# Where the terms of a state-space sum are added: VectorE and PSUM, or accumulating DMAs into DRAM

## The edit

The sum over the states moves to DRAM. All four turned tiles of a step are scaled by ScalarE (`term`) into one of three SBUF buffers. GpSimd issues a DMA of 1 MB for each step that adds the buffer to one of two sums in DRAM (`add_up`), the first of a sum without adding; steps alternate between the two sums, and each add waits for the one before it in its sum. After each issue GpSimd writes one element and waits for that write. The skip term `D*u` starts one sum by a plain DMA (`skip_out`); at a unit's end both sums are read back (`y_in`) and added by TensorE while it turns them. The scans are cut to one block of 512 columns. The identity matmuls, the VectorE sums, `y` and their semaphores go. Two PSUM banks now hold turned tiles, the gate's tanh goes into buffers that exist anyway, all gates of a unit come before its turned sums, and the scheduler's durations and its choice among orders are adapted.

```diff
-KEPT = (0,)
-MIX_BANK, TURNED, DECAY_BANKS = 5, (2,), (6, 7)
-NDEC, NST, NB = len(DECAY_BANKS), 3, 3
+MIX_BANK, TURNED, DECAY_BANKS = 5, (2, 4), (6, 7)
+NDEC, NST, NB, NTERM = len(DECAY_BANKS), 3, 3, 3
+TERMS, SUMS = NS + 1, 2
+sum_of, sum_no = lambda m: (m + 1) % SUMS, lambda m: m // SUMS + 1
+term_of = lambda m: m // NS * TERMS + 1 + m % NS
...
     def fetch(m):
-        step("SP", 100, "b_fetch", m, after=[("POOL", "feed", m - NB, 1)] + [("SP", "b_out", m // NS)], lag=2300)
+        step("SP", 100, "b_fetch", m, after=[("POOL", "feed", m - NB, 1)] + [("SP", "b_out", m // NS)], lag=6500)
...
+            step("POOL", 950, "add_up", m, after=[("ACT", "term", m, UK - 1), ("POOL", "add_up", m - SUMS)] +
+                 [("SP", "skip_out", u)] * (n == 1), lag=11500)
...
+        y_rows = nc.dram_tensor("y_rows", (NU, SUMS, P, UK * DI), F32, kind="Internal").ap()
...
+                def y_in(u):
+                    sp.wait_ge(S["delta_done"], delta_no(min(u + 1, NU - 1)))
+                    for s in range(SUMS):
+                        sp.wait_ge(S[f"added_{s}"], 16 * NS // SUMS * (u + 1))
+                        sp.dma_start(y_back[s], y_rows[u, s].rearrange("p (k d) -> p k d", d=DI)).then_inc(S["y_in"], 16)
...
+                def add_up(m):
+                    u, n = divmod(m, NS)
+                    to, done = y_rows[u, sum_of(m)], S[f"added_{sum_of(m)}"]
+                    g.wait_ge(S["term_done"], UK * (m + 1))
+                    if sum_no(m) > 1:
+                        g.wait_ge(done, 16 * (sum_no(m) - 1))
+                    if n == 0:
+                        g.dma_start(to, flat(terms[:, term_of(m) % NTERM])).then_inc(done, 16)
+                    else:
+                        if n == 1:
+                            g.wait_ge(S["skipped"], 16 * (u + 1))
+                        g.dma_start(to, flat(terms[:, term_of(m) % NTERM]), accum_op=ALU.add).then_inc(done, 16)
+                    G.memset(even[:, :], 0.0).then_inc(S["pool_even"], 1)
+                    g.wait_ge(S["pool_even"], m + 1)
...
-                def accumulate(m, k):
+                def term(m, k):
                     u, n = divmod(m, NS)
...
+                    a.wait_ge(S["hT_ps"], UK * m + k + 1)
+                    if k == 0:
                         if n == 0:
                             a.wait_ge(*freed("turn_c", u))
+                        if term_of(m) >= NTERM:
+                            a.wait_ge(*landed(term_of(m) - NTERM))
+                    A.activation(terms[:, term_of(m) % NTERM, k, :], bank(TURNED[k % len(TURNED)]), ACT.Copy,
+                                 scale=csb[:, u % 2, k, NS + n:NS + n + 1]).then_inc(S["term_done"], 1)
...
                     for k in range(UK):
-                        last = T.transpose(mix_bank("turn_y", u, d)[:, k * P:(k + 1) * P], y[:, u % 2, k, d * P:(d + 1) * P], ident[:, :])
+                        for s in range(SUMS):
+                            last = T.matmul(mix_bank("turn_y", u, d)[:, k * P:(k + 1) * P], y_back[s][:, k, d * P:(d + 1) * P],
+                                            ident[:, :], start=(s == 0), stop=(s == SUMS - 1), is_transpose=True)
...
-                def scan(m, half):
-                    of = slice(half * ND // 2, (half + 1) * ND // 2)
-                    at = (ND * m + half * ND // 2) % NDEC
-                    v.wait_ge(S["decay_done"], ND * m + of.stop)
-                    v.wait_ge(S["drive_done"], 2 * m + half + 1)
-                    V.tensor_tensor_scan(flat(state[:, m % NST, of, :]), flat(decay[:, at:at + ND // 2, :]),
-                                         flat(state[:, m % NST, of, :]), 0.0, ALU.mult, ALU.add)\
-                        .then_inc(S["scan_done"], 1)
+                def scan(m, d):
+                    c = ND * m + d
+                    v.wait_ge(S["decay_done"], c + 1)
+                    v.wait_ge(S["drive_done"], 2 * m + d * 2 // ND + 1)
+                    V.tensor_tensor_scan(state[:, m % NST, d, :], decay[:, c % NDEC, :], state[:, m % NST, d, :], 0.0,
+                                         ALU.mult, ALU.add).then_inc(S["scan_done"], 1)
...
-                def accumulate(m, k):
-                    if k in KEPT:
-                        return
...
-                    V.scalar_tensor_tensor(y[:, u % 2, k, :], bank(TURNED[k % len(TURNED)]), csb[:, u % 2, k, NS + n:NS + n + 1],
-                                           y[:, u % 2, k, :], ALU.mult, ALU.add).then_inc(S["y_acc"], 1)
```

More of the change, by code:

```diff
@@ L81, in run @@
         return at
+PATIENCE_NS, ROUNDS = 40, 18
 HOP_NS = {("ACT", "ACT"): 50, ("ACT", "DVE"): 142, ("ACT", "PE"): 270, ("ACT", "POOL"): 218, ("ACT", "SP"): 145,
@@ L95 @@
 BY_SCALAR = [(which, u) for which, u in GROUPS if u > 0 and which != FFN2 or u + 1 < NU and which == FFN2]
-BY_VECTOR = [k for k in range(UK) if k not in KEPT]
 CHUNK = FF // 2
@@ L128, in step @@
         key = (engine, name, *args)
-        if engine == "POOL" and name != "load" or engine == "DVE" and (name in PORT_STEPS or PORT_PARTS.intersection(args)):
+        if engine == "POOL" and name not in ("load", "add_up") or engine == "DVE" and (name in PORT_STEPS or PORT_PARTS.intersection(args)):
             on_port.add(key)
@@ L256, in use @@
             same = engine == readers[-1][0] == last_use[1][0]
-            step(engine, ns, name, *args, after=[before], follows=last_use[1:] * same)
+            step(engine, ns, name, *args, after=[before, *also], follows=last_use[1:] * same)
             before = (engine, name, *args)
@@ L327, in mixer_end @@
     def mixer_end(u):
+        step("SP", 100, "y_in", u, after=[("POOL", "add_up", NS * (u + 1) - 1)] + [sp(u + 1, 1)] * (u + 1 < NU), lag=9000)
         def gate(d):
-            use("project_z", u, d, parts=[(1712, [sp(u, 1)] * (u + 1 == NU))], readers=[("ACT", 500), ("DVE", 600)])
+            use("project_z", u, d, parts=[(1712, [])], readers=[("ACT", 500), ("DVE", 600)],
+                also=[("POOL", "keep_resid", min(u + 1, NU - 1)), ("ACT", "turn_in", min(u + 1, NU - 1), KD - 1)] +
+                     [("DVE", "project_out", u - 1, UK // 2 - 1)] * (u + 1 == NU))
         def gated(d, bank=MIX_BANK):
-            use("turn_y", u, d, parts=[(450, [("DVE", "accumulate", NS * (u + 1) - 1, UK - 1), ("DVE", "keep_out", u),
+            use("turn_y", u, d, parts=[(880, [("SP", "y_in", u),
                                               ("POOL", "keep_resid", min(u + 1, NU - 1))])],
@@ L338, in mixer_end @@
                 gate(d)
+            for d in range(ND):
                 gated(d)
@@ L369, in mixer_scan @@
                     step("ACT", 613, "decay", m, d,
-                         after=[sp(u, half if u == 0 else 1), ("DVE", "scan", c // ND, c % ND * 2 // ND), ("DVE", "clear_first")])
-                step("DVE", 2210, "scan", m, half, after=[("ACT", "decay", m, d), ("POOL", "carry_in" if u % PER_SEQ else "feed", m, half)])
+                         after=[sp(u, half if u == 0 else 1), ("DVE", "scan", c // ND, c % ND), ("DVE", "clear_first")])
+                    step("DVE", 1130, "scan", m, d, after=[("ACT", "decay", m, d), ("POOL", "carry_in" if u % PER_SEQ else "feed", m, half)])
             if u % PER_SEQ + 1 < PER_SEQ:
-                step("ACT", 100, "carry", m, after=[("DVE", "scan", m, 1)])
+                step("ACT", 100, "carry", m, after=[("DVE", "scan", m, ND - 1)])
             for k in range(UK):
                 t = UK * m + k - len(TURNED)
[L376 to L379, removed]
-                if k in KEPT:
-                    step("PE", 896, "keep", m, k, after=[("ACT", "accumulate", m, k)] + [("DVE", "keep_out", u - 1)] * (n == 0))
-        step("DVE", 660, "keep_out", u, after=[("PE", "keep", NS * (u + 1) - 1, KEPT[-1])])
-    reader = lambda k: "ACT" if k in KEPT else "DVE"
+                step("PE", 470, "turn_h", m, k, after=[("DVE", "scan", m, ND - 1), ("ACT", "term", t // UK, t % UK)] + [("ACT", "skip", 0, ND - 1)] * (t < 0))
+                step("ACT", 613, "term", m, k, after=[("PE", "turn_h", m, k), ("ACT", "skip", u, ND - 1)] +
+                     ([("POOL", "add_up", m - NTERM)] if n >= NTERM else [("SP", "skip_out", u)] * n))
+            step("POOL", 950, "add_up", m, after=[("ACT", "term", m, UK - 1), ("POOL", "add_up", m - SUMS)] +
+                 [("SP", "skip_out", u)] * (n == 1), lag=11500)
     mixer_start(0)
@@ L428, in plan, with replay @@
         return {k: starts[k] + took[k] for k in steps}, order
-    def replay(order, phase, late):
+    def replay(order, phase, seed):
+        rng = np.random.default_rng(seed)
+        off = dict(zip(steps, rng.uniform(0.98, 1.04, len(steps))))
+        late = dict(zip(steps, rng.uniform(0.75, 1.5, len(steps))))
         clock, port_free, free = Clock(phase), 0, dict.fromkeys(ENGINES, 0)
@@ L442, in ready @@
                     return None
-                when = max(when, ends[k] + (hop and hop + late * steps[k][1]))
```

(36 more changed lines are left out.)

86 lines of the change are left out of this document (28 added, 58 removed).

## The program it belongs to

```python
x = x + 0.5 * ffn(layernorm(x))                      # fp4-quantized gate/up/down
x = x + mamba(layernorm(x))                          # selective scan, below
x = x + 0.5 * ffn(layernorm(x))
# mamba, for 512 channels and 16 states n, over 1024 tokens t of a sequence:
h[n, t] = exp(delta[t] * A[n]) * h[n, t-1] + delta[t] * u[t] * B[n, t]
y[t]    = sum over n of C[n, t] * h[n, t]  +  D * u[t]
out     = (y * silu(z)) @ w_out + residual
```

## Where the time went without the edit

| | before |
|---|---|
| median of 3 runs | 895.08 us (894.7 to 929.95) |
| profiled execution | 894.26 us, span of the slowest core 892.5 us |
| spans of the 8 cores | 888.2 to 892.5 us, granted TensorE clock 0.898 to 0.904 |
| busy: TensorE / VectorE / ScalarE / GpSimd | 705.6 / 801.4 / 491.3 / 486.4 us |
| chain of waits by engine | TensorE 33%, VectorE 32%, issue 17%, ScalarE 12%, GpSimd 4%, DMA 1% |
| DMA | 25.65 MB, mean 29 GB/s |

### One profiled run, no edit

The page is one execution under the profiler, slowest core; times in us unless marked ns, Lnnn a source line. Parts: engine busy times, 40 slices in busy tenths (PEclk is TensorE's granted clock), DMA queues, the critical chain, the costliest instruction groups (busy, mean ns, idle before and its releaser), DMA issues.

```text
span 892.5 us, 9728 instructions; the slowest of 8 cores (888.2 to 892.5 us)
## 1 busy us (share of the span) xinstructions
PE 705.6 (79%) x2900; PEld 439.9 (49%) x2900; DVE 801.4 (90%) x1051; ACT 491.3 (55%) x1018; POOL 486.4 (54%) x357
## 2 busy tenths in 40 slices
PE   0679998686679678886787797789598969889896
PEld 0356646444246455653355464436355645556664
DVE  6798878899999999998999999998999999999873
ACT  3736565873485455584586449657455445553331
POOL 2624313855367865585558956454985656560311
PEclk9999989798779789997999698898679988999998
DMA  8100010100000100000100110110001100100000
GB/s 260 10 0 2 0 38 0 48 24 25 25 24 12 37 24 24 25 25 24 38 24 12 36 36 25 30 26 24 30 25 41 30 25 30 36 7 7 12 13 19
DMA packets 20389, 25.65 MB, mean 29 GB/s; under 512 B 5536, under 2 KB 11552, under 8 KB 20336
## 3 DMA queue, kind: packets, MB, share of 16 engines
q1 hardware_dynamic: 20336, 25.02, 9.6%
HBM read 22.79 MB, written 2.23 MB: 28 GB/s over the span
## 4 chain that ended last, share of the span: by engine, by line
PE 33%; DVE 32%; issue 17%; ACT 12%; POOL 4%; DMA 1%; DVEq 0%; POOLq 0%; SPq 0%; ACTq 0%
DVE state L1419 11%; PE ps L1259 10%; PE ps L1286 6%; DVE y L1442 6%; PE ps L1195 6%; DVE conv L1365 3%; ACT ps L1018 2%; PE ps L1173 2%; PE ps L1205 2%; PE ps L1232 2%; POOL state L822 1%; ACT summed L915 1%; PE ps L1149 1%; PE ps L1271 1%; ACT kept L1040 1%
## 5 line engine op out<-in xcount | busy, mean ns | idle before, releaser
L822 POOL TENSOR_TENSOR state<-du,b_sb 128x1024 f32<-128x1024 f32 x128 | 306.1, 2413 | 175.4 <-PE ps L1195 163.8
L1419 DVE TENSOR_TENSOR_SCAN state<-ps,state 128x1024 f32<-128x1024 f32 x128 | 291.8, 2280 | 7.8 <-ACT ps L1018 7.4
L1195 PE MATMUL ps<-ident,state 128*128 128x128 f32 x1024 | 185.8, 311 | 99.2 <-DVE y L1442 74.6
L1195 PEld LDWEIGHTS ps<-ident,state 128*128 128x128 f32 x1024 | 132.8, 157 | 208.9 <-DVE y L1442 129.1
L1018 ACT ACTIVATE ps<-delta,a_neg 128x511 f32<-128x511 f32 x256 | 167.0, 682 | 119.4 <-DVE state L1419 117.9
L1259 PE MATMUL ps<-wgu,xqT 128*128 128x352 f32 x512 | 181.2, 482 | 12.3 <-ACT xqT L1055 6.6
L1442 DVE SCALAR_TENSOR_TENSOR y<-ps,csb,y 128x512 f32<-128x512 f32 x192 | 141.5, 737 | 22.8 <-PE ps L1195 22.3
L1259 PEld LDWEIGHTS ps<-wgu,xqT 128*128 128x128 f32 x512 | 93.9, 199 | 65.2 <-issue 27.5
L1286 PE MATMUL ps<-wd,hqT 128*128 128x256 f32 (+1 forms) x384 | 105.8, 412 | 6.9 <-ACT hqT L1093 6.8
L855 POOL TENSOR_TENSOR hq<-hq,h_scale 128x704 f32<-128x704 f32 x32 | 48.3, 1511 | 99.3 <-DVE hq L595 99.3
L1286 PEld LDWEIGHTS ps<-wd,hqT 128*128 128x128 f32 (+1 forms) x384 | 72.2, 201 | 36.3 <-issue 14.0
(11 more groups left out here) (149 smaller groups left out, 1007.7 us busy)
## 6 DMA issues: line engine op xcount, KB each, us to landing
b_sb<-b_rows SPq DMA_DIRECT2D x64, 256.0 KB, 3.1
tokens<-in_L_attn_x SPq DMA_DIRECT2D x4, 512.0 KB, 9.9
out<-tokens SPq DMA_DIRECT2D x16, 128.0 KB, 1.7
win<-in_L_attn_w_in SPq DMA_DIRECT2D x1, 1024.0 KB, 10.7
y<-in_L_ffn_w_down SPq DMA_DIRECT2D x1, 704.0 KB, 8.6
delta<-in_L_ffn_w_gate SPq DMA_DIRECT2D x1, 512.0 KB, 5.4
du<-in_L_ffn_w_up SPq DMA_DIRECT2D x1, 512.0 KB, 8.9
wout<-in_L_attn_w_out SPq DMA_DIRECT2D x1, 512.0 KB, 10.3
```

Of the source, the lines that this page charges most:

```text
L822: ins = G.tensor_tensor(state[:, m % NST, of, :], du[:, u % 2, of, :], b_sb[:, m % NB, :].unsqueeze(1).to_broadcast([P, ND // 2, UT]), ALU ...
L1195: last = T.transpose(bank(TURNED[k % len(TURNED)])[:, d * P:(d + 1) * P], state[:, m % NST, d, k * P:(k + 1) * P], ident[:, :])
L1419: V.tensor_tensor_scan(flat(state[:, m % NST, of, :]), flat(decay[:, at:at + ND // 2, :]), flat(state[:, m % NST, of, :]), 0.0, ALU.mult, ...
```

## Forecast, written ahead of the run

VectorE set the pace before; afterwards four engines stand close, none clearly the bound. 895 minus 141 gives 754, plus about 50 us for waits and about 15 us at the end: 819 us, range 780 to 875 us.

## On the chip

New time over old: 0.9641, so faster.

| | before | after |
|---|---|---|
| median | 894.89 us | 865.97 us (862.03 to 893.16, 4 runs) |
| ratio | 1 | 0.9641, 95% interval 0.9554 to 0.9727 |
| profiled execution, span of its slowest core | 894.26, 892.5 us | 863.22, 861.4 us |
| spans of the 8 cores | 888.2 to 892.5 us | 840.5 to 861.4 us |

The kernel is 3.6% faster, some 32 us, where 76 were forecast.

A forecast was written before the change was run, and what follows sets the result against it.

The forecast's parts named there:

- 895 minus 141 on the pacing engine gives 754: On VectorE, the pacing engine: removing 192 sums of 0.737 us, 141.5 us, takes the time from 895 to 754 us.
- hide: Accumulating DMAs: at 12 us each, two chains allow a tile every 6 us, against about 11 us needed, so they hide.
- About 50 us for waits: ScalarE and VectorE, at their new loads, wait on each other; about 50 us of the gain is given back.
- each scan wait less, for one decay instead of two: VectorE's scans: 256 of half the width, hardly cheaper in sum, each waiting for one decay instead of two.
- About 15 us at the end: Before the last output projection: the last sum must land and be read back, about 15 us given back.
- The strongest way to the other side, 30 us per accumulation: DRAM accumulations take 30 us with two in flight, making about 1010 us; chance of over 2% slower 0.15.
- ScalarE at 622 us as a new near-bound: ScalarE's scalings go from 64 to 256, about +131 us, to about 622 us, one of four engines close together.

## Review

### Why the forecast was right in direction and wrong in size

The forecast was 819 us, from 895; by the measured ratio of 0.9641 it became some 863 us. The main cause of the gain is what it named: 192 VectorE sums, 141.5 us by their own records, went from the engine that set the pace, and VectorE's busy time fell from 801.4 to 709.3 us. The step that failed is the size of this term. On the slowest cores of the two profiled executions, busy time fell by 92 us where the forecast took off 141, and idle time grew by 61 us where it gave back 65 (50 for waits, 15 at the end). The first difference, 49 us, less the second, 4 us, makes the shortfall of some 44 us. Of the 49 us about half were never there to gain, since records of neighbouring instructions overlap; the other half are instructions that stayed and took longer.

Two costs that it did not charge are the main cause of the shortfall by the runs, which won 43 us back without them: VectorE's SBUF-only instructions being held up by GpSimd's, above all by its products `delta*u*B` (called collisions here: 52.9 us in the mean of the cores, 23.5 before), and the late landing of DMAs, of the accumulating ones and of the small loads beside them. The second lies in the idle time, which the forecast had given back for other reasons. With both cut (accumulating DMAs of 64 of 2048 columns, products of 64 of 512) the kernel took 820.64 us. That this is the forecast's number is luck, since its terms were then off both ways: in the mean of the cores VectorE was busy 680.0 us, 121 less than before and not 141, and idle 134.7, 46 more than before and not 65.

- *"895 minus 141 on the pacing engine gives 754."* This step failed. Records of neighbouring instructions overlap: without the 192 sums, counting overlaps once, VectorE was busy 686.9 us, so they had been worth 114.5, not 141.5 (four smaller instructions that went with them were worth 2.4 more). And the rest grew by 25: the scans of half the width cost 300.3 us instead of 291.8, and collisions grew from 23.7 to 46.8 on these cores, together a little more than 25, since overlaps grew too. The forecast took the untouched instructions to keep their durations. The trace of before already held the warning: 19 of VectorE's instructions a core were stretched, always beside GpSimd, while the order kept all 48 taps of the convolution clear of it (753 ns at most).
- *The DMAs "hide", with 12 us for each and 11 us needed.* This failed as well. The landing was right, 12.6 us in the median, but it goes up to 20.4, and the need was wrong: the issues stand 8.2 us apart in the median, and 7.7 where the DMAs move 64 columns and land in 2.6 us, since steps come in bunches between other work, not at the mean of the whole span. From 230 to 262 us of the trace one chain's landings take 16.5 and 14.9 us in a row, and two such chains allow a sum every 8 us, no more. With the DMAs alone cut to 64 columns the kernel took 847.89 us, 13 us less by the ratios. The 256 KB loads of `B` beside the sums, which the forecast did not look at, landed in 8.6 us instead of 3.1; what they cost apart from the sums wasn't tried.
- *Neither alone is the cause.* GpSimd's products cut to 64 of 512 columns, alone, gave 844.6 us, and GpSimd's waits for the sums rose from 35 to 97 us. Plain writes instead of accumulating ones, landing in 5.5 us, gave 870.4, because collisions rose from 53 to 68 us. Leaving the DMAs out altogether gave 889.12, with collisions of 96 us. One number for "cost of the DMAs" doesn't exist; what a late or an early DMA does to the moments of GpSimd's products counts as well.
- *Late GpSimd is not the cause.* With both costs cut, but GpSimd kept nearly as busy as with whole products by fills that read nothing (513 us against 556), cores with a clock of 0.876 or more took 811.6 to 819.3 us, against 810.5 to 817.7 without the fills. The kernel before gained only 0.5% when its products were cut to 64 of 512 columns.
- *"About 50 us for waits."* Idle time within the scans grew from 37.6 to 89.5 us, so the size was right. The reason was right in part: VectorE's scans waited 30.3 us for ScalarE's decays, 7.4 before, but 13.6 with the DMAs cut to 64 columns, so much of that wait came from the DMAs. The forecast also had each scan wait less, for one decay instead of two; that didn't show.
- *"About 15 us at the end" for the last sum.* From the last scan to the end it takes 107.2 us, and 107.3 with the DMAs cut to 64 columns, so the last sum's landing adds nothing there. The stretch grew from 83.7, mostly by two more feed-forward tiles; VectorE's idle time in it grew by 8 us. The time to read the sums back wasn't tried apart.
- *The strongest way to the other side, 30 us per accumulation,* did not come: the largest was 20.4.
- *ScalarE at 622 us as a new near-bound.* It was busy 597.5 us, and with half the columns of its scalings left out (553.0 us busy) the time stayed at 866.21 us.

Why the products fall beside other VectorE instructions once DMAs set GpSimd's pace is argued, not shown: before, GpSimd waited 163.8 us for TensorE ahead of its products, and in step with the scans; after, that wait is 10.1 us. The schedulers of both kernels plan GpSimd's compute steps and the VectorE steps named in `PORT_STEPS` and `PORT_PARTS` one after another (`on_port`), so a collision of these means that the run left the plan; the plan counts 11.5 us for the landing of an add and 6.5 us for a load of `B`, where 12.6 and 8.6 were measured. What the one-element write after each issue is worth (23.0 us of GpSimd's time) wasn't tried.

### What to carry to other kernels

When work leaves a pacing engine, subtract the busy time that is unique to it (here 114.5 us, not 141.5), and ask what the remaining instructions of that engine will meet once the other engines run at other moments. In these runs VectorE instructions with SBUF operands alone waited for GpSimd instructions that read SBUF (taps of 0.75 us took up to 2.76), so look at min, median and max of one form, not at its mean. A DMA is hidden only if its landing under load fits the pace of the stretch where it runs, in bunches, not the mean over the span; and small loads beside it land later too. In a program with a fixed order, removing a cost can make the kernel slower; cut two suspected costs together as well as singly before calling either one small.

### What the runs showed of the hardware

- Adding in the DMA is dear: 64 transfers of 1 MB from SBUF to DRAM took 43.3% of 16 engines' span when 60 of them added, 19.1% when all were plain writes, and landed in 12.6 and 5.5 us. GpSimd's instruction for one took 0.87 us and 0.61 us. For the plain one, the fit for one DMA in the Trainium skill, page "DMA: Bandwidth & Descriptors", section "Anatomy of one DMA — SWDGE (gpsimd) path", makes an estimate of 4.4 us for 1 MB. The measured 5.5 us is 1.1 us above it.
- The small loads beside them suffer: the 256 KB rows of `B` landed in 3.1 us before, in 8.6 us beside the accumulating DMAs, in 4.9 beside plain writes and in 3.3 beside accumulating DMAs of 64 of 2048 columns.
- A VectorE instruction with SBUF operands alone waits for the end of a GpSimd instruction that reads SBUF and then runs about its own time: taps of 0.75 us took up to 2.76 us. Scans with one operand in PSUM kept their 1.2 us beside a product. GpSimd fills, which only write, left collisions at 15.7 us, where whole products gave 51.0.
- Cores that ran alike no longer do: spans of 888.2 to 892.5 us before, 840.5 to 861.4 after (844.0 to 860.2 in another run), 810.5 to 817.7 with both costs cut. The metric takes the slowest core, so about 11 us of the 850.3 us mean to the 861.4 us maximum are spread.
